# A decoder layer on eight cores: the order of the first loads, of the first turns, and the count of dummy matmuls

**Profile.** How to read it: one execution, slowest core, us unless ns; L and a number is a source line. 1 busy time by engine, 2 the same in 40 slices (tenths; PEclk the granted TensorE clock), 3 DMA queues, 4 the chain that set the end, 5 groups by cost and what they waited for, 6 DMA issues and landing times.

```text
span 249.2 us, 6130 instructions; the slowest of 8 cores (248.5 to 249.2 us)
## 1 busy us (share of the span) xinstructions
PE 233.9 (94%) x2597; PEld 195.4 (78%) x2597; DVE 144.0 (58%) x291; ACT 113.5 (46%) x180; POOL 150.8 (61%) x82
## 2 busy tenths in 40 slices
PE   1979999999999989999999999999999999989994
PEld 1969988888889767678999887778876767868783
DVE  3635655568676772373734466675675237999332
ACT  2284532544766544505259536777665752010000
POOL 5099673157699733005269999888997995050500
PEclk9999999999999999999999999999999999999999
DMA  6999809851122200019960459122216020000022
GB/s 143 294 330 337 292 4 249 266 187 46 45 87 84 87 4 3 0 40 272 330 203 3 137 193 281 70 84 88 84 20 239 7 80 0 3 0 0 0 87 84
DMA packets 9119, 29.66 MB, mean 119 GB/s; under 512 B 1146, under 2 KB 1540, under 8 KB 9092
## 3 DMA queue, kind: packets, MB, share of 16 engines
q1 hardware_dynamic: 8496, 28.22, 36.4%
q10 hardware_dynamic: 596, 1.05, 1.1%
HBM read 28.22 MB, written 1.05 MB: 117 GB/s over the span
## 4 chain that ended last, share of the span: by engine, by line
PE 78%; DVE 11%; DMA 4%; issue 2%; ACT 2%; POOL 1%; SPq 1%; DVEq 0%
PE acc L846 14%; PE acc L847 12%; PE acc L848 12%; PE acc L1022 11%; PE heads L962 6%; PE heads L1007 6%; DMA w_raw<-in_chunks 4%; PE heads L848 3%; PE heads L846 3%; PE heads L847 3%; DVE mx L773 3%; PE heads L936 1%; PE heads L997 1%; PE acc L976 1%; PE heads L967 1%
## 5 line engine op out<-in xcount | busy, mean ns | idle before, releaser
L363 POOL TENSOR_TENSOR w_lo<-w_raw,w_hi 128x1024 fp32r<-128x1024 f32 x43 | 102.1, 2397 | 61.9 <-ACT w_hi L503 55.0
L503 ACT ACTIVATE w_hi<-w_raw 128x1024 fp32r<-128x1024 f32 x43 | 44.5, 1058 | 5.9 <-POOL w_raw L453 2.7
L846 PE MATMUL acc<-ht_hi,w_hi 128*128 128x256 f32 x144 | 43.3, 301 | 1.6 <-DVE ht_lo L661 1.6
L773 DVE TENSOR_REDUCE mx<-heads 128x4 fp32r<-128x1024 f32 (+1 forms) x32 | 33.5, 1088 | 15.7 <-PE heads L962 9.2
L847 PE MATMUL acc<-ht_hi,w_lo 128*128 128x256 f32 x144 | 40.6, 282 | 0.0
L848 PE MATMUL acc<-ht_lo,w_hi 128*128 128x256 f32 x144 | 40.6, 282 | 0.0
L846 PEld LDWEIGHTS acc<-ht_hi,w_hi 128*128 128x128 f32 x144 | 27.4, 190 | 6.1 <-issue 5.0
L847 PEld LDWEIGHTS acc<-ht_hi,w_lo 128*128 128x128 f32 x144 | 27.5, 191 | 0.2
L848 PEld LDWEIGHTS acc<-ht_lo,w_hi 128*128 128x128 f32 x144 | 27.5, 191 | 0.0
L543 ACT ACTIVATE probs_a<-heads 128x1024 f32<-128x1024 f32 (+1 forms) x16 | 13.8, 915 | 17.9 <-PE heads L1013 13.0
L543 ACT ACTIVATE probs_b<-heads 128x1024 f32<-128x1024 f32 (+1 forms) x16 | 13.8, 916 | 11.1 <-PE heads L1013 7.6
(11 more groups left out here) (213 smaller groups left out, 487.0 us busy)
## 6 DMA issues: line engine op xcount, KB each, us to landing
w_raw<-in_chunks SPq DMA_DIRECT2D x43, 512.0 KB, 6.1
xres<-in_x SPq DMA_DIRECT2D x4, 256.0 KB, 4.7
c_raw_lo<-in_ctx SPq DMA_DIRECT2D x2, 512.0 KB, 8.9
out_x<-xres ACTq DMA_DIRECT2D x4, 256.0 KB, 2.4
bo_sb<-in_bo SPq DMA_DIRECT2D x1, 512.0 KB, 7.7
c_raw_hi<-in_chunks SPq DMA_DIRECT2D x1, 512.0 KB, 7.7
c_raw_lo<-in_chunks SPq DMA_DIRECT2D x1, 512.0 KB, 8.5
h_raw_hi<-in_chunks SPq DMA_DIRECT2D x1, 512.0 KB, 6.6
```

What stands on the lines that cost most here:

```text
L363: tensor_tensor(lo, raw_place(c), hi.bitcast(FP32), ALU.subtract).then_inc(lo_split[PLACE[c]], 1)
L503: return nc.scalar.activation(dst, src, ACT.Copy)
L773: nc.vector.reduce_max(mx[n % 2][:, qt, :].rearrange("p (g d) -> p g d", d=HD)[:, :, 0], by_block_of_heads[:, :, qt, 0:nk], AX.X).then_inc ...
L846: high = nc.tensor.matmul(dst, left[0], right[0], start=first, stop=False)
```

**Starting point.**

| | us |
|---|---|
| time, median of 3 runs | 266.74 |
| the three runs | 266.86, 251.41, 266.74 |
| the profiled execution's own time | 251.03 |
| its span, slowest core | 249.2 |
| spans of the 8 cores in it | 248.5 to 249.2 |
| PE (TensorE matmul) busy | 233.9 (94%) |
| PEld (weight load) busy | 195.4 (78%) |
| POOL (GpSimd) busy | 150.8 (61%) |
| DVE (VectorE) busy | 144.0 (58%) |
| ACT (ScalarE) busy | 113.5 (46%) |
| the chain that ended last: PE | 78% of the span |
| the chain that ended last: DMA | 4% of the span |

**Task.**

```python
def reference(x, ctx, ...):
    x = x + self_attention(layernorm(x), Wq, Wk, Wv, Wo)              # rope, causal
    x = x + cross_attention(layernorm(x), ctx, Wq, bq, Wk, bk, Wv, bv, Wo, bo)
    x = x + fp8_linear(layernorm(x), weight, weight_scale)            # per 128-block
    return x
```

**Change tried.** x is loaded alone at first. Its first halves go on SyncE's DMA queue and its second halves on ScalarE's, and SyncE issues no weight until the first half of both row tiles has landed. The turns of x, their high copies and their low parts go half by half instead of row tile by row tile, and the first projection waits for the banks of the first half before its step k = 0 and for those of the second before k = 4. The dummies ahead of the turns go from 84 to 40. In the second timeline the last entry of `HI_SLOTS` is 79 instead of 77.

```diff
 HI_SLOTS = [(3, 11, ..., 67, 75),
-            (3, 5, 11, ..., 67, 69, 75, 77)]
+            (3, 5, 11, ..., 67, 69, 75, 79)]
...
-WARM_UP = {"before x": 84, "x": 16, "before y": 0, "y": 16}
+WARM_UP = {"before x": 40, "x": 16, "before y": 0, "y": 16}
...
+        def load_x(queue, tt, half):
+            cols = slice(half * HALF, (half + 1) * HALF)
+            queue.dma_start(xres[:, tt, cols], x[tt, :, cols]).then_inc(x_in[2 * tt + half], 16)
...
         def _(sp):
             for tt in range(TT):
-                for half in range(2):
-                    cols = slice(half * HALF, (half + 1) * HALF)
-                    sp.dma_start(xres[:, tt, cols], x[tt, :, cols]).then_inc(x_in[2 * tt + half], 16)
+                load_x(sp, tt, 0)
+            sp.wait_ge(x_in[2], 16)
             load_up_to(CHUNK["K0.1"])
...
         def _(act):
+            for tt in range(TT):
+                load_x(act, tt, 1)
             for row, src in ((0, bq2), (D // P, bk2)):
...
             for c in range(K_CHUNKS):
                 split_hi(act, scalar_copy, c)
-            for tt in range(TT):
-                for half in range(2):
+            for half in range(2):
+                for tt in range(TT):
                     transposed_high("x", tt, half, ht)
...
             def transposed_low(phase, tt, half, to):
-                dve.wait_ge(tr_hi, (PHASES[phase] * TT + tt) * 2 + half + 1)
+                dve.wait_ge(tr_hi, half * TT + tt + 1 if phase == "x" else (PHASES[phase] * TT + tt) * 2 + half + 1)
...
-            for tt in range(TT):
-                for half in range(2):
+            for half in range(2):
+                for tt in range(TT):
                     transposed_low("x", tt, half, ht)
...
         def _(pe):
             pe.wait_ge(ones_row, 1)
-            for tt in range(TT):
-                transpose_in("x", tt)
+            for half in range(2):
+                for tt in range(TT):
+                    pe.wait_ge(xn_ready, tt + 1)
+                    transpose_half("x", tt, half)
...
             warm_up("x")
-            for tt in range(2 * TT):
-                wait_drained(pe, f"x{tt}")
             for i in range(K_CHUNKS):
                 for k in range(KT):
+                    if i == 0 and k % (KT // 2) == 0:
+                        for tt in range(TT):
+                            wait_drained(pe, f"x{2 * tt + k // (KT // 2)}")
                     project(f"K0.{i}", k, ht)
```

More of the change, by code:

```diff
@@ L69 @@
 HI_SLOTS = [(3, 11, 13, 19, 27, 29, 35, 37, 43, 45, 51, 53, 59, 61, 67, 75),
-            (3, 5, 11, 13, 19, 21, 23, 27, 29, 35, 37, 43, 45, 51, 53, 59, 61, 67, 69, 75, 77)]
+            (3, 5, 11, 13, 19, 21, 23, 27, 29, 35, 37, 43, 45, 51, 53, 59, 61, 67, 69, 75, 79)]
 HI_AT = [dict(zip(HI_SLOTS[0], HI_ORDER[HI_FIRST:CHUNK["V1.0"]])),
```

**Estimate beforehand.** TensorE was taken to bound the kernel, its matmuls being 78% of the chain of waits. Order by halves 1.25 us plus earlier landing 1.2 us made 2.45 us; 251.4 - 2.4 = 249.0 us, range 246.8 to 251.2 us.

**After the run.** The kernel now needs 1.3% more time.

The changed kernel took 254.72 us (median of 4 runs, 253.19 to 256.38). It is slower than the kernel before by a ratio of 1.0129, with a 95% interval of 1.0078 to 1.0181, which is about 3.2 us.

The account below looks back on a forecast made before the run.

Parts of the forecast that it names:

- The bytes ahead of K0.1's end are nearly the same, so I credit only 1.2 us of an earlier landing.: Opening, weight chunk K0.1: despite the weights being held while x loads, it was forecast to land 1.2 us earlier.
- A microsecond by which the first projection starts earlier should reach the end nearly whole.: First projection, starting at 16.90 us: since TensorE bounds the kernel, an earlier start was to shorten the total almost equally.
- The order by halves, 1.25 us.: Start of the first projection: waiting for two ht_lo instead of four was to save 2 x 0.62 = 1.25 us.
- x on two queues, about 2 us earlier.: Loading of x in the opening: alone on two queues, x was to land about 2 us earlier.
- It kept its speed over the 1.59 us wait before 16.90 us, so I expect little from that.: TensorE before the transposes: some 2 us idle after the 40 dummies, which end near 9.5 us, was to matter little.
- The way to a slower kernel: Opening: held weights put K0.1's landing past 14.5 us, first matmuls at half speed for 3 us; about 252.5 us.
- The split at slot 79: The split moved to slot 79 was forecast to be worth nothing.

**Why the prediction was wrong.**

The prediction was 249.0 us (246.8 to 251.2), a gain of 2.4 us; the kernel became 3.2 us slower. The main cause is the hold, SyncE's wait for the first half of the second row tile of x before it issues a weight. Added alone to the kernel before, that one line gave 254.47 us, a ratio of 1.0106; taken alone out of the changed kernel, it brought the ratio from 1.0129 to 1.0014.

- **"The bytes ahead of K0.1's end are nearly the same, so I credit only 1.2 us of an earlier landing."** This is the step that failed most: the prediction took K0.1, the second weight chunk and the last thing that the first projection waits for, to land 1.2 us earlier. The bytes are the same, but the time in which they can flow is not. The weights were issued at 7.52 us instead of 2.91 us on core 7, the DMA engines stood at 17% and 29% from 6 to 10 us where they had been at 95% and 97%, and K0.1 landed at 14.39 us instead of 12.20 us, 2.2 us later. On the four cores that lost time it landed at 13.4 to 14.7 us, against 11.2 to 12.5 us on the eight cores before. The first projection then waited, and the matmuls behind the wait ran at the lower clock: on core 0 the first two projections started 1.63 us later than before and took 1.5 us longer, together 3.1 us, and its span grew by 3.0 us. The Trainium skill, in "DMA: Bandwidth & Descriptors", section "Anatomy of one DMA — SWDGE (gpsimd) path", says that a wait on a semaphore is done by the sequencer that issues the transfer, while the DMA engines only consume what is queued. The trace of core 7 agrees, for transfers that SyncE issues: the awaited piece of x came by 7.5 us, the first weight was issued at 7.52 us, and the engines had little to do until then and for some 2 us after.

- **"A microsecond by which the first projection starts earlier should reach the end nearly whole."** This missed a gate. ScalarE splits chunks 2 to 5 before it makes the high part of the first projection, K0.0, which frees the PSUM bank of the third projection, Q0.0, so Q0.0 starts no earlier than 1.99 us after V0.1, the sixth chunk, has landed. Before the change this left 1.2 us on core 5 (21.74 us allowed, 22.92 us taken). After it, core 5 started its first projection 2.5 us earlier and ended 0.4 us earlier. Core 7 got V0.1 at 24.58 us instead of 19.40 us and started Q0.0 3.9 us later (26.57 against 22.69 us). With some 17 matmuls of Q0.0 at 0.21 us instead of 0.12 us, 1.6 us more, this makes 5.5 us, which is the growth of its span (249.1 to 254.6 us). Core 7 is the only one of the four that lost time which this gate held up; on the others it took nothing, and with the hold as the only change the three slowest cores did not wait at it either. So the gate ate the gain of the fast cores and made the slowest core of one execution slower still, while the loss in the main comes from K0.1. The gate is read from the rows of several kernels; moving the two high parts ahead of the splits, which would test it directly, was not tried.

- **The order by halves, 1.25 us.** The mechanism was right and the term too large. Alone it moved the start of the first projection from 16.1-16.9 us to 15.3-16.0 us, and the time by a ratio of 0.9971 (0.9955 to 0.9986), 0.7 us. By the means of the eight cores the first projection started 0.92 us earlier, since on five of them TensorE was by then busy with dummies and turns right up to it, and the third 0.76 us earlier, since V0.1 took some of the rest.

- **x on two queues, about 2 us earlier.** This came in part on four cores (x was normalised 1.0 to 1.5 us earlier on 1, 2, 5 and 6; on core 5 from 9.28 us instead of 10.51 us) and hardly at all, by at most 0.4 us either way, on the rest (on core 7 from 10.58 us instead of 10.85 us). The Trainium skill, in "Trainium Kernel Development and Optimization", section "Key Constraints", says that transfers issued from different engines share the same 16 DMA engines, and that issuing from several saves only issue time. The trace agrees: with the changed kernel's hold taken out and 84 dummies x was normalised from 9.4 to 11.5 us on the eight cores, against 10.3 to 11.0 us before. With two queues the first piece also came late on some cores. On core 7 it was usable at 6.25 us instead of 3.87 us, and the statistics could not start early. It was so on four of the eight cores in each of the four kernels with two queues (5.5 to 6.6 us), while in each of the four with one queue all cores had it by 4.2 us. The ratio of the kernel without the hold and with 84 dummies, 0.9953 (0.9933 to 0.9973), overlaps that of the order by halves alone, so no gain of the two queues is shown.

- **The dummies: "It kept its speed over the 1.59 us wait before 16.90 us, so I expect little from that."** The prediction expected some 2 us of idle time behind the 40 dummies and no lower clock from it. The idle time came, and the second half failed, as a smaller part. With 40 dummies as the only change the kernel was 0.41% slower (0.25% to 0.56%), about 1.0 us: TensorE idled 2.33 us on core 3, and the granted clock then read 0.50 from 14 to 16 us. A wait of 1.59 us behind 84 dummies and the turns was no evidence for a longer one behind 40. The Trainium skill, in "TensorE: Matmul & The Clock Gate", Part 1, describes the lower clock as the default, which activity releases; this trace agrees, with 0.50 at 14 to 16 us and 1.00 from 18 us on, when the projections ran.

- **The way to a slower kernel** was named: K0.1 past 14.5 us and the first matmuls at half speed for 3 us, 252.5 us, held for unlikely. It is what happened: K0.1 landed at 14.4 to 14.7 us on three cores, and on core 0 the first 16 matmuls ran at half speed, 3.6 us in all. Its price was too low by 2.2 us. On core 7 of the profiled execution the second gate explains the rest; but the hold alone took 254.47 us with no wait at that gate on its three slowest cores, so the price was also low for the first gate itself.

- **The split at slot 79** was expected to be worth nothing. It was not tried by itself.

The parts do not simply add: the 40 dummies cost 0.6% without the hold (1.0014 against 0.9953) and next to nothing with it (1.0129 against 1.0112), which fits that the late weights make TensorE wait and its clock fall anyway; the second difference is well inside the intervals.

**What to carry to other kernels.**

Before crediting a transfer with an earlier landing, write down when each transfer behind it can be issued: the same bytes with an empty queue in between land later. Follow an early start through to every later gate, and give each its slack before the change; here the sixth weight had 1.2 us on core 5 and none on core 2. Where an engine takes its work in program order, the gate can be an instruction that has nothing to do with the one that waits.

**What the runs showed of the hardware that was not expected.**

- With the same program the eight cores got x at different times. After the change the first piece was usable at 3.7 to 3.9 us on cores 1, 2, 5 and 6 and at 6.0 to 6.4 us on cores 0, 3, 4 and 7; in the changed kernel with 84 dummies the late ones were 0, 3, 5 and 6. It goes with the two queues for x: four cores were late (5.5 to 6.6 us) in each of the four kernels that had them, and none in the four with one queue (3.4 to 4.2 us). Why these cores and not the others is left open.
- The length of an idle stretch alone does not tell whether TensorE's clock falls. On core 7 a wait of 1.73 us behind the 40 dummies of the changed kernel was followed by a granted clock of 0.50 from 14 to 16 us, and a wait of 1.78 us behind the 84 dummies and the turns of the kernel before was not. On core 2 of the changed kernel a wait of only 1.10 us behind the 40 dummies was followed by turns that took 3.65 us instead of 1.94 us, and its recorded clock was 1.00 throughout; so it was on the slowest core of the kernel with 40 dummies alone, whose turns also took 3.65 us. The record reads 1.00 at the very start as well, where the first 25 dummies of the kernel before took 105 ns each, while from 10 to 12 us 39 ran in 2 us. So the time of the instructions is the safer sign.
